# Graph convolutions: the wait for VectorE's dst one-hots moves from PE to ScalarE, and PE's four waits for masked rows become two

## The diff under test

PE no longer waits for VectorE's dst one-hots (`od_ready`); ScalarE waits for them, between its five Abs and the Relu whose increment PE waits for. Of PE's waits for `mk_done`, group 0's stays, group 1's waits for all three increments of the group before, and those of group 2 and ahead of the scatter are left out. VectorE counts `oht_done` once for five instructions.

```diff
-                sp.wait_ge(oht_done[p - 1], PAIRS * OC if p == 3 else NSUP * NC)
+                sp.wait_ge(oht_done[p - 1], PAIRS * OC if p == 3 else NSUP)
...
-                    sp.wait_ge(oht_done[p], s * NC + NC)
+                    sp.wait_ge(oht_done[p], s + 1)
...
                         act.wait_ge(of_abs[p], (off + c) * OA + OA)
+                        act.wait_ge(od_ready[p], off + c + 1)
                         act.sem_inc(s_turn, 1)
...
-                    pe.wait_ge(oht_done[p], s * NC + NC)
+                    pe.wait_ge(oht_done[p], s + 1)
                     for g in range(3):
                         if GROUPS[b][g] == 0:
                             continue
-                        pe.wait_ge(mk_done[p], s * 3 + (g + 1))
+                        if g < 2:
+                            pe.wait_ge(mk_done[p], s * 3 + (1, 3)[g])
...
-                    pe.wait_ge(mk_done[p], s * 3 + 6)
+                    if not ahead:
+                        pe.wait_ge(mk_done[p], s * 3 + 6)
...
                         pe.wait_ge(of_ready[p], off + c + 1)
-                        pe.wait_ge(od_ready[p], off + c + 1)
...
                 for c in range(NC):
-                    V.tensor_scalar(oht[:, b, c, 0:m * P], vb[:, b, 0:m * P], pid_c[:, c:c + 1], None,
-                                    ALU.is_equal).then_inc(oht_done[p], 1)
+                    ins = V.tensor_scalar(oht[:, b, c, 0:m * P], vb[:, b, 0:m * P], pid_c[:, c:c + 1], None,
+                                          ALU.is_equal)
+                ins.then_inc(oht_done[p], 1)
```

## The program it belongs to

```python
loop = jnp.arange(N, dtype=edge_index.dtype)
row = jnp.concatenate([edge_index[0], loop])
col = jnp.concatenate([edge_index[1], loop])
deg = jax.ops.segment_sum(jnp.ones_like(col, dtype=x.dtype), col, num_segments=N)
dinv = jnp.where(deg > 0, jax.lax.rsqrt(deg), 0.0)
norm = dinv[row] * dinv[col]

def gcn_conv(h, W, b):
    hw = h @ W
    msg = hw[row] * norm[:, None]
    agg = jax.ops.segment_sum(msg, col, num_segments=N)
    return agg + b
h = jnp.tanh(gcn_conv(x, W1, b1))
h = jnp.tanh(gcn_conv(h, W2, b2))
```

## Where the time went without the edit

| what | value |
|---|---|
| three executions, timed | 4000.93, 4000.78, 3992.43 us |
| median | 4000.78 us |
| span of the profiled execution (its own time is not listed apart) | 3991.2 us |
| PE, DVE, ACT, POOL busy, whole span | 86%, 83%, 73%, 70% |
| stretch with both convolutions | about 3020 to 3980 us |
| 3100 to 3200 us: PE, DVE, ACT, POOL busy | 87.91, 81.47, 59.87, 75.90 us |
| gathers of POOL in that stretch | 80 |
| PE waiting for ScalarE's Relu (both convolutions) | 1.4 us, 5 times |
| PE waiting for masked rows (both convolutions) | 26.9 us, 41 times |

### One profiled run, no edit

One profiled execution on the slowest core, in us unless ns is written; L12 is line 12 of the kernel. 1 busy time (PEld: TensorE's weight loads), 2 busy tenths in 40 slices (PEclk: granted clock), 3 DMA queues, 4 the chain that ended last, 5 costly groups with the idle time before them and its releaser, 6 DMA issues.

```text
span 3991.2 us, 107346 instructions
## 1 busy us (share of the span) xinstructions
PE 3446.4 (86%) x29290; PEld 2896.2 (73%) x29291; DVE 3308.7 (83%) x6453; ACT 2902.0 (73%) x3881; POOL 2781.9 (70%) x2702
## 2 busy tenths in 40 slices
PE   3459999999999699999999996888886888878887
PEld 3438888888888577777777776888885777757775
DVE  6789999999999788888888887888876887768876
ACT  2139999999999599999999994555533566646665
POOL 4347777777777477777777765787754777657774
PEclk9989999999999899999999997887777999989999
DMA  6011111111111321111111111111101222222221
GB/s 81 28 14 24 26 24 24 24 24 24 24 24 26 21 29 31 29 31 31 29 31 29 31 30 28 32 32 32 32 19 28 45 44 42 37 35 45 43 41 29
DMA packets 284088, 125.43 MB, mean 31 GB/s; under 512 B 178942, under 2 KB 258770, under 8 KB 284054
## 3 DMA queue, kind: packets, MB, share of 16 engines
q1 hardware_dynamic: 186838, 89.52, 9.7%
q0 software_dynamic: 83104, 29.07, 8.5%
q10 hardware_dynamic: 14112, 6.43, 0.7%
HBM read 123.01 MB, written 1.78 MB: 31 GB/s over the span
## 4 chain that ended last, share of the span: by engine, by line
PE 37%; POOL 23%; issue 21%; DVE 10%; DMA 4%; DVEq 4%; POOLq 0%; ACT 0%; SPq 0%; ACTq 0%
POOL gb L463 17%; PE ps L769 10%; PE ps L785 10%; PE ps L891 6%; POOL gb L453 6%; PE ps L840 2%; PE ps L775 2%; PE ps L683 2%; PE ps L907 2%; DMA eat<-vtab 2%; DMA gb<-table,idx 1%; DVE oht L1428 1%; DVE rest L1038 1%; DVE xt L1158 1%; PE ps L903 1%
## 5 line engine op out<-in xcount | busy, mean ns | idle before, releaser
L463 POOL DMA_INDIRECT gb<-table,idx x1568 | 1618.0, 1032 | 565.1 <-issue 451.3
L453 POOL DMA_INDIRECT gb<-table,idx x1029 | 1077.1, 1047 | 500.2 <-issue 441.7
L769 PE MATMUL ps<-big,oh 128*128 128x290 f32 (+1 forms) x7840 | 1264.9, 308 | 1.7 <-DVE big L1198 1.7
L769 PEld LDWEIGHTS ps<-big,oh 128*128 128x128 f32 x7840 | 1071.3, 191 | 124.6 <-DVE big L1198 2.2
L785 PE MATMUL ps<-w,ht 128*128 128x320 f32 x3136 | 1008.5, 444 | 119.0 <-DVE xt L1158 106.5
L563 ACT ACTIVATE oh<-iota_f,src_n 128x640 fp32r<-128x640 f32 x1372 | 1024.7, 815 | 0.0
L566 ACT ACTIVATE oh<-oh,ones 128x2560 fp32r<-128x2560 f32 (+1 forms) x392 | 849.4, 2167 | 12.8
L785 PEld LDWEIGHTS ps<-w,ht 128*128 128x128 f32 x3136 | 556.5, 191 | 380.5 <-DVE xt L1158 176.4
L1158 DVE TENSOR_TENSOR xt<-ps,gb 128x640 f32<-128x640 f32 x784 | 642.0, 819 | 77.6 <-PE ps L785 25.9
L649 ACT ACTIVATE rest<-rest,dst_f x1220 | 382.9, 389 | 317.7 <-PE ps L907 265.9
L1166 DVE TENSOR_REDUCE msg<-xt 128x80 f32<-128x1280 f32 (+1 forms) x392 | 580.2, 1480 | 0.0
(11 more groups left out here) (226 smaller groups left out, 2897.0 us busy)
## 6 DMA issues: line engine op xcount, KB each, us to landing
gb<-table,idx POOLq DMA_INDIRECT x2597, 2.4
eat<-in_eat SPq DMA_DIRECT2D x196, 192.0 KB, 2.4
eat<-vtab SPq DMA_DIRECT2D x98, 160.0 KB
eat<-vtab SPq DMA_DIRECT2D x49, 288.0 KB
eat<-vtab SPq DMA_DIRECT2D x98, 128.0 KB
rest<-in_edge_attr ACTq DMA_DIRECT2D x98, 64.0 KB, 1.9
idx<-in_src SPq DMA_DIRECT2D x245, 4.0 KB
idx<-in_dst SPq DMA_DIRECT2D x196, 4.0 KB, 1.5
```

Of the source, the lines that this page charges most:

```text
L453: nc.gpsimd.indirect_dma_start(out=(gb if p == 2 else gr)[:, b, t, 0:tabw[p]], out_offset=None, in_=tabs[p], in_offset=bass.IndirectOffset ...
L463: nc.gpsimd.indirect_dma_start(out=gb[:, b, t, 0:tabw[p]], out_offset=None, in_=tabs[p], in_offset=bass.IndirectOffsetOnAxis(ap=idx[:, b, ...
L769: mm = nc.tensor.matmul(out, oh5[:, b, t, c * P:(c + 1) * P], big[:, b, t, 0:W], start=False, stop=False, skip_group_check=True)
```

## Timing with the edit

The kernel needs nearly the same time, 0.29% less.

| | before | with the change |
|---|---|---|
| median of 22 executions each | 3999.06 us | 3986.26 us |
| lowest and highest | 3988.69 to 4015.45 us | 3978.93 to 4000.88 us |
| ratio | | 0.9971, 95% interval 0.9963 to 0.9979 |

The account below looks back on a forecast made before the run. The prediction took PE as the busiest engine in the graph convolutions, 88.3 of 100 us in a late stretch, with GpSimd close behind. Terms: -5 + 4, about -1 us, giving 4000 us, within 3986 to 4014.

Parts of the forecast that it names:

- The saving on PE: Graph convolutions, between last gather and first scatter matmul: dropped waits save 0.05 us in some 100 late groups, 5 us.
- What GpSimd takes back in the early groups: Early halves of the two graph convolutions: GpSimd takes PE's saving back, so only the late halves gain.
- The tie of ScalarE to VectorE: ScalarE's Relu of a window now starts after VectorE's part of it; counted as 4 us lost in late pairs.
- late pairs of windows: Groups with two windows where VectorE is late: PE loses up to 0.9 us; 0.1 us for some 36, 4 us.
- The typical pair: Second window of a two-window group: ready 4.3 us after VectorE with handovers, PE asks after 4.5, so it just fits.
- The dropped increments: The four increments VectorE drops save nothing, since PE waits for the fifth anyway.

## Review

### Why the time ended where it did

The prediction was about 1 us less than before, 4000 us, within 3986 to 4014. The median came to 3986.26 us, 0.29% faster than before. The range held it by 0.26 us, which is luck: by the medians the change is worth 12.8 us and not 1, and the likeliest outcome of the forecast, within 0.2% (0.53), did not come. One term was mis-sized, and it is the one that decides.

For what follows: a group is 1024 edges. PE first selects source rows by matmul (the gather), then adds all rows of the group before into the sums (the scatter), once for each window of 128 nodes, one or two a group. Late groups are the last 63 of the 98 of each convolution. The higher and the lower clock are TensorE's two levels, 2.4 and 1.2 GHz, at which the matmuls of the gather start 0.10 and 0.20 us apart.

**The saving on PE was sized too small.** The step was: no idle time shows on PE between the last gather matmul and the first scatter matmul, so the dropped waits are worth some 0.05 us for each of 100 late groups, 5 us. Idle time cannot show a delay of that size there: a gather matmul is recorded with 0.27 us and the next one starts 0.10 us after it. Register work, branches and waits stand in PE's queue between the weight loads. A wait for VectorE's dst one-hots, satisfied as a rule, held that queue for 106 ns; the register instruction of a dropped wait for masked rows ahead of a scatter held it for 95 ns. In one group before, the last gather matmul starts at 3706.53 us and the last register instruction ahead of the scatter at 3706.52, so the first scatter matmul starts only at 3706.73, 0.20 us after the gather; from there weight loads and register instructions alternate, one tile after the other, and the first four matmuls start 0.13 to 0.15 us apart. In such a group after the change the first scatter matmul starts 0.10 us after the last gather matmul, like one more of the gather. So the queue was late, by a part ahead of the scatter and by more inside it, where the profile counts the time as busy. Where the lower clock made a gather long, the queue had time to catch up: in the kernel before, the scatter of a late one-window group took 0.57 us behind such a gather (mean of 12) and 0.97 us behind one at the higher clock (mean of 70).

With the dst wait alone moved, the kernel took 0.9982 of its time (0.9968 to 0.9995), and a late one-window group at the higher clock 0.12 us less. With the masked-row waits alone left out it took 0.9966 (0.9954 to 0.9978), about 14 us less, and such a group 0.10 us less. Both together gave 0.18 us, 1.58 instead of 1.76. PE's idle time for masked rows stayed the same, 26.9 and 27.3 us, so the dropped waits had not blocked it. That is the main cause: PE's instruction queue has 534 entries less, 5118 to 4584, in a stage where PE leads. In the last 63 of the 98 groups of the two convolutions that came to 11.1 us less, 595.8 to 584.7: the scatters lost 14.3 us and the way to them 2.2, against the 5 that were forecast, and other parts took some back. The forecast had also counted two dropped waits in each of 196 groups; it was 290 in all, two in most groups with five selected tiles and one in those with four.

**What GpSimd takes back in the early groups was right.** Groups 2 to 35 of the two convolutions took 311.6 us before and 314.7 after; GpSimd started a gather each 1.26 us there in both. No changed kernel was shorter there.

**The tie of ScalarE to VectorE was seen rightly, and its size is about right, in part by luck.** The change makes ScalarE's last step for a window wait for VectorE's part; the prediction had 4 us for late pairs of windows. With the tie added to the kernel before and PE's wait kept, it became slower by 0.13% (0.01 to 0.24), about 5 us, of which its trace shows 1.2 us in second windows. In the whole change the step from a group's first window to its second rose from 1.19 to 1.30 us in the late groups, 4.8 us over 42 pairs. With the tie turned round, so that VectorE waits for ScalarE, which is ahead anyway, it fell to 1.08 us, and the kernel took 0.9958 of its time (0.9939 to 0.9976). The typical pair, though, did not "just fit", as the prediction had it: 1.30 against 1.08 us is 9.3 us in those 42 pairs. The loss was partly hidden in what PE could have won.

**The dropped increments save nothing**, as predicted: with them alone the ratio was 0.9996 (0.9987 to 1.0004).

Open: how much the moved wait adds to the left-out ones. The late stretches of the profiles say about nothing (584.7 us against 584.9 without it), the times say anything between nothing and 7 us: without it the change took 0.9984 (0.9974 to 0.9993), with it 0.9971. Late groups at the higher clock gain 0.07 us by it with one window and lose 0.04 with two, some 4 us over 84 and 42 of them (an estimate, uncertain by nearly as much). And where the rest of the tie's 5 us lies is not shown.

### What to carry to other kernels

On an engine that leads, count the instructions that only wait or set registers, not only the waits that show: a wait that another one already covers is worth removing even where it never blocks, here 0.1 us each. Busy time can hide them, so compare the start times of the same few matmuls, and only in groups that ran at the same clock. Where one engine must vouch for another, let the one that is late wait for the one that is ahead; the other way round tied the early one down here, and PE's second windows came 0.22 us later.

### What the runs showed of the hardware

All in the trace before: a wait as an instruction of its own is recorded with 51 ns, and PE's next register instruction starts 106 ns after it (median of 244); a register instruction that carries a wait is recorded with 32 to 36 ns, and the next one starts 96 ns after it (median of 584). Where the granted clock was low in a gather, the scatter behind it was quicker, 0.57 us instead of 0.97, since PE's queue had caught up. Five increments on VectorE's instructions against one made no difference: 383 ns for one source one-hot before, 386 ns with that alone changed and 386 ns after.
